# Moving two thirds of the post-attention rows into the attention loop of a small language-model tower

## What was changed

The new function h0_tiles makes h0 of a group of tiles on TensorE; the first four groups (16 tiles) are made in the last turn of the attention loop, ahead of the output product of batch 14, in the PSUM banks 0, 2, 3 and 4, and the last group (2 tiles) behind the product of batch 15. VectorE computes h1 of group 0 after batch 13's row and of groups 1 and 2 after batch 14's, with a scale fetched for those 12 tiles inside the loop (Sqrt on ScalarE, its table loaded one turn earlier); the remaining six tiles follow the row statistics of tiles 0 to 7. The turn of the weights (turn) comes after the third group's transposes and uses one bank; the 11 products of spin that stood behind it are gone. The token differences are computed in turn 6 of the loop. The scaling of the logits is in four pieces, the first two before the second set of factors.

```diff
@@ -438,6 +438,8 @@
         TILES4 = [(4 * k, min(4, NB - 4 * k)) for k in range(5)]
+        BANKS4 = (0, 2, 3, 4, 1)
+        EARLY = 3
         TOTALS = (5, 5)
...
@@ -802,6 +804,13 @@
+            def h0_tiles(k):
+                i0, n = TILES4[k]
+                for i in range(n):
+                    last = expand(ps[:, BANKS4[k], i * P:(i + 1) * P], i0 + i, HC, HC + D)
+                last.then_inc(h0_again, 1)
             pe.wait_ge(shift_ready, 4)
...
@@ -823,6 +832,12 @@
                     last.then_inc(u_ready, 1)
+                if n == NB + 1:
+                    pe.wait_ge(q_shifted, NB)
+                    pe.wait_ge(k_exp_ready, NB)
+                    pe.wait_ge(u_scaled, NB)
+                    for k in range(4):
+                        h0_tiles(k)
                 if 0 <= n - 3 < B:
...
@@ -837,35 +852,23 @@
             pe.wait_ge(q_exp_ready, NB)
-            pe.wait_ge(k_exp_ready, NB)
-            pe.wait_ge(u_scaled, NB)
-            for k, (i0, n) in enumerate(TILES4):
-                for i in range(n):
-                    last = expand(ps[:, k, i * P:(i + 1) * P], i0 + i, HC, HC + D)
-                last.then_inc(h0_again, 1)
-                if k == 1:
-                    rows_out(B - 1)
+            rows_out(B - 1)
+            h0_tiles(4)
...
+                c = 2 * P if banks[0] == banks[1] else 0
                 for k in range(2):
                     tp(ps[:, banks[0], k * P:(k + 1) * P], tile(8 * k, 8 * k + 8), ident)
-                tp(ps[0:2 * EH, banks[1], 0:P], tile(B, NB), ident).then_inc(pairs_turned, 1)
-            pe.wait_ge(weights_spread, 1)
+                tp(ps[0:2 * EH, banks[1], c:c + P], tile(B, NB), ident).then_inc(pairs_turned, 1)
             pe.wait_ge(context_scaled, B)
-            pe.wait_ge(rows_taken, B)
-            turn(lambda i0, i1: pxw[:, i0 * EH:i1 * EH], (7, 5))
-            spin(11, 6)
             for k in range(6):
...
                         pe.wait_ge(xnt_ready, k - 1)
-                    if k == 0:
-                        pe.wait_ge(pairs_ready, 1)
                     for i in range(n):
...
@@ -873,9 +876,14 @@
                     for i in range(n):
-                        mm(ps[:, k - 1, i * P:i * P + E], xnT[:, (i0 + i) * P:(i0 + i + 1) * P], wrc,
+                        mm(ps[:, BANKS4[k - 1], i * P:i * P + E], xnT[:, (i0 + i) * P:(i0 + i + 1) * P], wrc,
                            start=True, stop=True).then_inc(logits_ready, 1)
+                if k == 2:
+                    pe.wait_ge(weights_spread, 1)
+                    pe.wait_ge(rows_taken, B)
+                    turn(lambda i0, i1: pxw[:, i0 * EH:i1 * EH], (7, 7))
+            pe.wait_ge(pairs_ready, 1)
             pe.wait_ge(token_diffs, 1)
...
@@ -1139,26 +1147,33 @@
                     A_(wrc, ps[:, 7, 0:E], ACT.Copy)
+                if n == NB - 1:
+                    A_(dum2, wrt[:, E:E + 1], ACT.Sqrt)
+                if n == NB:
+                    act.wait_ge(att_var, 1)
+                    A_(rstd[:, 0:4 * EARLY], lnv[:, 0:4 * EARLY], ACT.Sqrt).then_inc(att_std, 1)
...
                     q32 = slice(32 * q, 32 * q + 32)
-                    ins = A_(a[q32, 2 * P:BC], ps[0:2 * EH, banks[1], q32], ACT.Copy)
+                    c = (2 * P if banks[0] == banks[1] else 0) + 32 * q
+                    ins = A_(a[q32, 2 * P:BC], ps[0:2 * EH, banks[1], c:c + 32], ACT.Copy)
                 ins.then_inc(pairs_ready, 1)
-            act.wait_ge(att_var, 1)
-            A_(rstd, lnv, ACT.Sqrt).then_inc(att_std, 1)
-            turned(wbis, (7, 5), 1)
             for k, (i0, n) in enumerate(TILES4):
...
                 A_(h1p[:, 0, i0:i0 + n], h1[:, i0:i0 + n], ACT.Copy).then_inc(h1_part1_ready, 1)
-                if k == 4:
+                if k == 1:
+                    act.wait_ge(att_var, 2)
+                    A_(rstd[:, 4 * EARLY:NB], lnv[:, 4 * EARLY:NB], ACT.Sqrt).then_inc(att_std, 1)
+                act.wait_ge(xn_turned, k + 1)
+                A_(xnT[:, i0 * P:(i0 + n) * P], ps[:, 5 + k % 2, 0:n * P], ACT.Copy).then_inc(xnt_ready, 1)
+                if k == 2:
                     act.wait_ge(h1_var, 1)
                     A_(rstd2[:, 0:8], lnv2[:, 0:8], ACT.Sqrt).then_inc(h1_std, 1)
-                act.wait_ge(xn_turned, k + 1)
-                A_(xnT[:, i0 * P:(i0 + n) * P], ps[:, 5 + k % 2, 0:n * P], ACT.Copy).then_inc(xnt_ready, 1)
+                    turned(wbis, (7, 7), 1)
...
@@ -1377,6 +1392,20 @@
             ins.then_inc(neg_max_ready, 1)
+            def att_variance(c):
+                vec.tensor_scalar(lnv[:, c], mv[:, c, 1], EPS, None, ALU.add).then_inc(att_var, 1)
+            def h1_rows(k):
+                i0, n = TILES4[k]
+                dve.wait_ge(h0_again, k + 1)
+                for i in range(i0, i0 + n):
+                    ins = vec.scalar_tensor_tensor(out=h1[:, i, :], in0=ao[:, i, :], scalar=rstd[:, i:i + 1],
+                                                   in1=ps[:, BANKS4[k], (i - i0) * P:(i - i0 + 1) * P],
+                                                   op0=ALU.mult, op1=ALU.add)
+                ins.then_inc(h1_ready, 1)
...
@@ -1408,6 +1437,13 @@
                         .then_inc(context_scaled, 1)
+                if n == 6:
+                    dve.wait_ge(loaded_tokens, 16)
+                    done(vec.tensor_tensor(vtok, xtok[:, :], cfv("rowbase"), ALU.add))
+                    vec.tensor_tensor(g0[:, 0:NTT - 1], vtok[:, 1:NTT], vtok[:, 0:NTT - 1], ALU.subtract)
+                    vec.memset(g0[:, NTT - 1:NTT], 0.0)
+                    vec.tensor_copy(g0[:, NTT:NTT + 1], vtok[:, 0:1])
+                    vec.tensor_copy(g0[:, NTT + 1:NTT + 2], cfv("pidx")).then_inc(token_diffs, 1)
                 b = n - 5
...
@@ -1427,6 +1463,15 @@
                     ins.then_inc(rows_taken, 1)
+                    if b == B - 3:
+                        dve.wait_ge(rows_taken, B - 2)
+                        att_variance(slice(0, 4 * EARLY))
+                        dve.wait_ge(att_std, 1)
+                        done(vec.reciprocal(rstd[:, 0:4 * EARLY], rstd[:, 0:4 * EARLY]))
+                        h1_rows(0)
+                    if b == B - 2:
+                        for k in range(1, EARLY):
+                            h1_rows(k)
...
@@ -1437,15 +1482,7 @@
             done(ins)
-            vec.tensor_scalar(lnv, mv[:, :, 1], EPS, None, ALU.add).then_inc(att_var, 1)
-            dve.wait_ge(att_std, 1)
-            done(vec.reciprocal(rstd, rstd))
-            for k, (i0, n) in enumerate(TILES4):
-                dve.wait_ge(h0_again, k + 1)
-                for i in range(i0, i0 + n):
-                    ins = vec.scalar_tensor_tensor(out=h1[:, i, :], in0=ao[:, i, :], scalar=rstd[:, i:i + 1],
-                                                   in1=h0ps(i), op0=ALU.mult, op1=ALU.add)
-                ins.then_inc(h1_ready, 1)
+            att_variance(slice(4 * EARLY, NB))
...
@@ -1468,29 +1505,35 @@
+            def scaled_logits(k0, k1):
+                i0, i1 = TILES4[k0][0], TILES4[k1 - 1][0] + TILES4[k1 - 1][1]
+                n = i1 - i0 if k1 == k0 + 1 else 4
+                dve.wait_ge(logits_ready, i1)
+                return vec.tensor_tensor(
+                    px[:, i0:i1, :].rearrange("p (k i) e -> p k i e", i=n),
+                    ps[:, BANKS4[k0]:BANKS4[k1 - 1] + 1, :].rearrange("p k (i c) -> p k i c", i=4)[:, :, 0:n, 0:E],
+                    rstd2[:, i0:i1].rearrange("p (k i) -> p k i", i=n).unsqueeze(3).broadcast_to([P, k1 - k0, n, E]),
+                    ALU.mult)
             done(row_stats(0, 8))
             row_var(slice(0, 8))
+            dve.wait_ge(att_std, 2)
+            done(vec.reciprocal(rstd[:, 4 * EARLY:NB], rstd[:, 4 * EARLY:NB]))
+            for k in range(EARLY, 5):
+                h1_rows(k)
             row_stats(8, 12)
...
             row_var(slice(8, NB))
-            dve.wait_ge(loaded_tokens, 16)
-            done(vec.tensor_tensor(vtok, xtok[:, :], cfv("rowbase"), ALU.add))
-            vec.tensor_tensor(g0[:, 0:NTT - 1], vtok[:, 1:NTT], vtok[:, 0:NTT - 1], ALU.subtract)
-            vec.memset(g0[:, NTT - 1:NTT], 0.0)
-            vec.tensor_copy(g0[:, NTT:NTT + 1], vtok[:, 0:1])
-            vec.tensor_copy(g0[:, NTT + 1:NTT + 2], cfv("pidx")).then_inc(token_diffs, 1)
+            dve.wait_ge(pairs_turned, 1)
+            dve.wait_ge(ln2_factors, 1)
+            scaled_logits(0, 1)
+            scaled_logits(1, 2)
             row_factors(slice(8, NB), 2)
             dve.wait_ge(ln2_factors, 2)
-            dve.wait_ge(logits_ready, NB)
-            vec.tensor_tensor(px[:, 0:B, :].rearrange("p (k i) e -> p k i e", k=4),
-                              ps[:, 0:4, :].rearrange("p k (i c) -> p k i c", i=4)[:, :, :, 0:E],
-                              rstd2[:, 0:B].rearrange("p (k i) -> p k i", k=4).unsqueeze(3)
-                              .broadcast_to([P, 4, 4, E]), ALU.mult)
```

(4 more changed lines are left out.)

## The computation

```python
x: (16, 512) token ids, 16 symbols
h = concat(emb_table[x], stft_features(one_hot(x)) @ proj_w + proj_b)   # 16 x 512 x 128
a = layernorm(layernorm(h)) * norm_gamma
q, k, v = split(a @ w_qkv.T)                   # 8 heads of 64
q = softmax(q, axis=-1) * 64 ** -0.5           # over the head's features
k = softmax(k, axis=-2)                        # over the 512 positions
context = k.T @ v                              # per batch and head, 64 x 64
h = h + layernorm((q @ context) @ w_out.T) * out_gamma
xf = layernorm(h)                              # 8192 x 128
Sm = softmax(xf @ W_router + b_router)         # 32 experts
G, idx = top_k(Sm.T, 256)                      # each expert takes its 256 best tokens
up = silu(xf[idx] @ W_up[e // 4] + b_up)       # 341 wide
y = zeros.at[idx].add(G * (up @ W_down[e] + b_down))
out = h + y
```

## Where the time went without the edit

| what | value |
|---|---|
| median of 3 runs | 456.3 us (456.14 to 457.1) |
| the profiled execution's own time | 455.6 us |
| its span in the trace | 453.6 us |
| TensorE (PE) busy | 336.1 us, 74% |
| VectorE (DVE) busy | 273.7 us, 60% |
| ScalarE (ACT) busy | 161.4 us, 36% |
| GpSimd (POOL) busy | 240.1 us, 53% |
| granted TensorE clock, mean | 0.867 of full speed |

### One profiled run, no edit

One profiled execution on the slowest core, in us unless ns is written; L12 is line 12 of the kernel. 1 busy time (PEld: TensorE's weight loads), 2 busy tenths in 40 slices (PEclk: granted clock), 3 DMA queues, 4 the chain that ended last, 5 costly groups with the idle time before them and its releaser, 6 DMA issues.

```text
span 453.6 us, 7430 instructions
## 1 busy us (share of the span) xinstructions
PE 336.1 (74%) x2651; PEld 243.4 (54%) x2651; DVE 273.7 (60%) x950; ACT 161.4 (36%) x315; POOL 240.1 (53%) x224
## 2 busy tenths in 40 slices
PE   6773779999999877867878776788666766668620
PEld 2431545788787644545546655665555554556510
DVE  5785968998887599847768797766532122221010
ACT  3340149665563477122414122243322222223300
POOL 3084007746554130000067876788888788888752
PEclk9978569999999989989889788898986789987865
DMA  6538973000000302363112322333323333333321
GB/s 183 134 86 251 299 239 83 2 3 1 1 2 1 124 1 73 87 183 118 48 43 43 45 40 48 38 48 48 45 41 52 48 41 44 49 49 46 43 20 17
DMA packets 39474, 31.37 MB, mean 69 GB/s; under 512 B 7681, under 2 KB 34599, under 8 KB 39439
## 3 DMA queue, kind: packets, MB, share of 16 engines
q1 hardware_dynamic: 27055, 21.23, 15.9%
q0 software_dynamic: 12384, 9.68, 15.0%
HBM read 18.94 MB, written 11.95 MB: 68 GB/s over the span
## 4 chain that ended last, share of the span: by engine, by line
PE 33%; DVE 19%; POOL 19%; issue 10%; DMA 8%; ACT 4%; SPq 4%; POOLq 0%; DVEq 0%; ACTq 0%
POOL out_dram L642 11%; DVE arB L1519 5%; POOL arC L628 5%; PE ps L1018 4%; DMA arC<-rows,rowi 4%; PE ps L1028 4%; PE ps L785 4%; PE ps L796 4%; PE ps L786 3%; PE ps L728 3%; SPq L534 2%; POOL ohl L564 2%; PE ps L835 2%; PE ps L754 2%; DMA cf<-in_const_f 1%
## 5 line engine op out<-in xcount | busy, mean ns | idle before, releaser
L642 POOL DMA_INDIRECT out_dram<-arC,toki x64 | 104.6, 1634 | 30.4 <-issue 15.5
L1634 DVE TENSOR_SCALAR arC<-ps,arC 128x128 f32<-128x128 f32 x64 | 19.5, 346 | 97.5 <-PE ps L1028 90.5
L1018 PE MATMUL ps<-arC,arA 128*128 128x256 f32 (+1 forms) x192 | 65.9, 483 | 15.5 <-ACT arC L1221 15.5
L628 POOL DMA_INDIRECT arC<-rows,rowi x64 | 64.3, 1005 | 23.5 <-issue 18.3
L1028 PEld LDWEIGHTS ps<-arA,arC 128*128 128x128 f32 (+1 forms) x384 | 59.9, 232 | 5.6 <-issue 2.6
L1229 ACT ACTIVATE arC<-ps,bup 128x256 f32<-128x256 f32 (+1 forms) x96 | 43.1, 473 | 47.8 <-PE ps L1018 47.6
L1028 PE MATMUL ps<-arA,arC 128*128 128x128 f32 (+1 forms) x384 | 59.2, 315 | 0.8 <-DVE arC L1634 0.8
L1018 PEld LDWEIGHTS ps<-arC,arA 128*128 128x128 f32 (+1 forms) x192 | 37.4, 214 | 30.2 <-ACT arC L1221 23.6
L1221 ACT ACTIVATE arC<-ps 128x256 f32<-128x256 f32 x32 | 12.3, 384 | 89.2 <-PE ps L1005 89.2
L1519 DVE SCALAR_TENSOR_TENSOR arB<-arB,cand 128x288 bf16<-128x288 f32 x84 | 39.1, 517 | 1.0
L600 POOL TENSOR_TENSOR arB<-arB,rq 128x512 f32<-128x512 f32 x18 | 18.8, 1042 | 35.5 <-issue 18.9
(11 more groups left out here) (258 smaller groups left out, 675.7 us busy)
## 6 DMA issues: line engine op xcount, KB each, us to landing
out_dram<-arC SPq DMA_DIRECT2D x16, 256.0 KB, 2.2
arA<-in_w_up SPq DMA_DIRECT2D x1, 1364.0 KB
arA<-in_w_down SPq DMA_DIRECT2D x1, 1360.0 KB
arA<-factors SPq DMA_DIRECT2D x6, 216.0 KB
rows<-arB SPq DMA_DIRECT2D x1, 1024.0 KB
arC<-rows,rowi POOLq DMA_INDIRECT x64, 2.6
out_dram<-arC,toki POOLq DMA_INDIRECT x64, 3.3
arA<-factors SPq DMA_DIRECT2D x6, 144.0 KB
```

The costliest lines, as they stand in the source:

```text
L628: pool.indirect_dma_start(xg[:, e % 4, h, :], None, table, bass.IndirectOffsetOnAxis(ap=rowi[:, 2 * e + h:2 * e + h + 1], axis=0))\
L642: pool.indirect_dma_start(out, bass.IndirectOffsetOnAxis(ap=toki[:, 2 * n + h:2 * n + h + 1], axis=0), eo[:, n % 4, h, :], None, compute_o ...
L1018: mm(ps[0:n, 1 + k, 0:CAP], wup[:, e // GS, k * P:k * P + n], xgT[:, e % 2, :], start=True, stop=True).then_inc(up_ready, 1)
```

## On the chip

Run time went down by 1.3%.

The changed kernel takes 450.88 us (median of 6 runs, 450.13 to 452.37) where the kernel before took 456.26 us (6 runs beside it): a ratio of 0.9874, 95% interval 0.9845 to 0.9904, or 5.4 us less. The profiled execution of the changed kernel took 451.07 us and its span is 449.0 us, against 455.6 us and 453.6 us of before.

A forecast was written before the change was run, and what follows sets the result against it. The prediction took TensorE to bound the attention loop and a VectorE chain to bound what follows the last batch. Savings of 3.16 + 0.1 + 0.3, about 3.5 us, from 456.3 gave 452.8 us, range 451.3 to 454.8.

The forecast's parts named there:

- The 12 tiles fit into VectorE's gaps: Last attention batches: h1 of 12 of 18 tiles, 3.16 us, fits VectorE's idle 1.57 and 3.02 us, the first gap widened.
- The last product of the loop 0.1 us earlier: End of the attention loop: 16 expansions now delay batch 14's product, not 8 the last one; it ends 0.1 us earlier.
- About 3.5 us earlier at the exponential: Loop's end to the logits' exponential: 3.16 for moved rows, 0.1 for the last product, 0.3 for the remaining scale.
- the remaining scale: After the loop: the last six tiles' scale is fetched behind the row statistics without a stop for ScalarE, about 0.3 us.
- All behind the exponential only moves along: Search, table writing and experts hang behind the exponential, so nearly all of the 3.5 us should reach the end.
- The strongest way to the other side: First token rows: without 11 filling products TensorE falls to 1.2 GHz, costing 5.8 us, giving 458.6 us; slower overall: chance 0.06.

## Afterwards

### Why the prediction was right on the rows and wrong on the size

The forecast was 452.8 us, 3.5 us faster, between 451.3 and 454.8 us; measured were 450.88 us and 5.4 us. The direction was right, the gain was half as large again, and the time lies 0.4 us under the range. The saving in the stage that the change works on was smaller than forecast, and the surplus came from a stage that the forecast held fixed, so a figure nearer to the forecast would have been luck.

The main cause of the outcome is not in the stage that the change works on (the end of the attention loop and the steps up to the exponential of the logits), but in the search behind it, where the rows of tokens are copied to one of five buffers and written to HBM. The change also takes 11 filling products (products that nobody reads, put there to keep TensorE busy) out of TensorE's work, and with them 22 instructions (a weight load goes with each product). This moves the place where TensorE's stream of instructions is next fetched, 16 KB at a time through the same DMA engines. In the kernel before that fetch fell 1.1 us behind the issue of the first write of token rows to HBM and lasted 2.0 us; the write needed 4.71 us to land instead of 2.30, ScalarE waited 8.28 us for its buffer instead of 5.75, and TensorE, idle meanwhile, worked on at about half its clock. This made the search 4.2 us longer. With nothing but 30 narrow products added at the start of the kernel before, which moves the fetch ahead of the write, the write landed in 2.28 us and that kernel took 452.02 us, a ratio of 0.9921 to before (0.9884 to 0.9958). With 11 narrow products added at the start of the changed kernel, which puts the fetch back, the write took 4.08 us and the kernel 453.83 us, a ratio of 0.9962 (0.993 to 0.9995). So about 4 us of the gain come from where the fetch falls (0.9962 less 0.9874, of 456 us, is 4.0 us; in the two traces the search differs by 3.9 us), and about 1.7 us (0.38%, interval 0.05 to 0.70%) from what the change does to the work. The other way round the parts are 3.6 us for the fetch (0.79%) and 2.1 us for the work (0.9921 less 0.9874), where the intervals of the two ratios overlap.

The Trainium skill, in Runtime: NRT & Kernel Launch, Instruction fetch mechanics, says that each engine's instructions are refilled in blocks of 16 KiB, 256 instructions, over a DMA queue of the sequencer's own, and that the cost of crossing a boundary is mostly hidden. The trace agrees on the size (21 packets for 2,651 products and as many weight loads); on the cost it differs here, for a fetch that fell behind another transfer's issue cost the kernel about 4 us.

Point by point:

- The 12 tiles fit into VectorE's gaps: right. VectorE's wait for batch 15's row fell from 3.02 to 0.56 us, and with these rows alone put back behind the loop the stretch to the exponential was 3.01 us longer, where 3.16 was forecast.
- The last product of the loop 0.1 us earlier: from batch 13's row to batch 15's the time shrank by 0.28 us.
- About 3.5 us earlier at the exponential (3.16 for the rows, 0.1 for the last product, 0.3 for the remaining scale): mis-sized, and too large. The stretch from batch 15's row shrank by 1.70 us, with the loop's tail by 2.0. The forecast put nothing for TensorE's share of this stage; all but the moved rows cost 1.3 us in place of giving 0.3. Without the filling products, and with TensorE's transposes spread over a longer stretch, its clock fell to 1.2 GHz from 159 us on, six us earlier than before, and ScalarE waited 1.12 us for the last tiles' transposes, with its table load and the rows ahead of the exponential still to come. With five filling products put back this wait was 0.16 us and the stretch to the exponential 1.08 us shorter.
- A further piece was not foreseen: the scale step of six values on VectorE, 0.17 us with the 12 tiles' rows put back behind the loop, took 1.03 us.

The two rows of it in the changed kernel, VectorE's and GpSimd's timeline:

```profile
154.62 1.03 DVE L1398 TENSOR_SCALAR lnv<-mv 128x6 f32<-128x6 f32 x1
```

```profile
154.47 1.16 POOL L613 TENSOR_TENSOR arB<-arA,arC 128x512 f32<-128x512 f32 x1 [2.48 <-ACT arC L1167]
```

Both end at 155.6 us. In four traces with the rows inside the loop the step takes 1.02 or 1.03 us and ends within 0.03 us of such a GpSimd instruction; with the rows put back no GpSimd instruction runs beside it, and it takes 0.17. That VectorE waited there for GpSimd is concluded from this; no run changed GpSimd alone. The Trainium skill, in SBUF — State Buffer, SBUF: two separate sides, says that VectorE and GpSimd share one pair of ports as an exclusive lock, which a VectorE instruction needs when it has two inputs in SBUF or works in a mode that uses two ports, and that the one who comes second is blocked for the whole instruction. The rows agree with that as far as they go: GpSimd started first, and which ports VectorE's step used no row shows.

- All behind the exponential only moves along: this is the step that failed. The gather-to-end stretch did (224.4 us in both traces), the search did not (34.91 and 30.73 us). The forecast treated a wait for a DMA, 4.71 us in the chain before, as a fixed length; it was 2.30 us after, because the instruction fetch had moved. In between, the exponential to the table's first write took 8.25 us before and 8.36 after: 18 filling products that stand ahead of the next turn, most of them at half clock, kept TensorE until 171.03 us. With the five filling products put back the stretch was 8.23 us, and in the changed kernel with eight buffers for token rows, where the clock was 0.50 from 157 us on, it was 8.88.
- The strongest way to the other side was a fall of TensorE's clock once the filling products are gone. It was forecast for the first rows of tokens, as 4 x 1.46 = 5.8 us. It came, but at the logits, where it cost 1.1 us, and not in the search; there the clock fell in the kernel before and not in the changed one. Its price was also too high: the 1.46 us were read at a clock of 0.56, and the same 12 products take 0.84 us at 1.00, so four such batches would have lost 4 x 0.62 = 2.5 us by these rows.

### What to carry to other kernels

Here 22 instructions more or fewer, far ahead, moved a whole kernel by most of a per cent, because they moved the instruction fetches of an engine against its transfers. So before a gain or a loss of that size is put down to the idea behind a change, look for instruction packets in the DMA view beside the longest DMA wait, and pad the stream of each version by a few dozen cheap instructions to see whether the difference stays. Where a ring of buffers waits for the first of a series of writes, that wait is not a constant: give the ring room, or keep large packets of other queues out of its way. Filling products that a change takes out need a test of their own: the moved rows gave 3.0 us, and five filling products put back gave 1.1 us more up to the exponential. A gain of the whole kernel from them was not shown (452.68 us in four runs, against 450.88).

### What the runs showed of the hardware

- A 16 KB instruction packet a microsecond behind the issue of a 256 KB write went with a landing of 4.71, 4.08 and 4.03 us in place of 2.28 to 2.36 us in the five traces where it fell elsewhere. The 4.03 us are from the kernel before with eight buffers, where no copy waited for it: there the search took 30.69 us, so it is the wait in the ring of five, and not the slow write by itself, that costs. Behind the packet the traffic of the write's queue nearly stopped (10 to 12 GB/s from 193.5 to 194.5 us in the kernel before, where 250 to 345 flow beside it), and one issue on SyncE took 2.24 us (1.60 and 1.64 in the other two) where the median is 0.37. In the changed kernel the packet falls among later writes, at 195.9 us and 0.92 us long; the traffic dips to 33 GB/s for a quarter of a microsecond, and nobody waits for it. How one packet does this was not tested.
- TensorE's granted clock fell to about half (0.56, and 0.54 then 0.50) behind idle times of 8.28 and 7.57 us on ScalarE's side, and stayed at 1.00 behind 5.75 and 5.85 us.
- Two stretches outside the stages of this change varied over the eight traces: the first gather to the end from 222.9 to 227.3 us, and the start to batch 15's row from 151.6 to 155.5 us. Single runs spread as widely (454.06 to 460.77 us for the kernel before in one sitting). Each kernel has one trace, so how the spread of one kernel divides is not shown, and the cause stays open. It is why differences of a microsecond are read from stretches of the traces here and not from medians.
